# Half of a mixture-of-experts sum moved to the matrix engine, and the first expert tiles issued in another order

## What was changed

In the last stage, tiles with an even number stay with DVE. The odd ones go to PE: ACT writes, for each rank and odd tile, a 128x128 fp32 matrix with the tile's 128 weights on the diagonal (`diag`, a ring of 8, L2227 of the changed kernel), PE multiplies it with the results (fp32, 256 columns, L2369) and accumulates the four ranks of a tile in one PSUM bank, and DVE adds the x rows from `rows` to that (L2294). ACT then issues the 16 stores in the order of the tiles, as before.

In the ramp: the load of the packed weights is issued after the second tile's load and no longer after the fourth's; ACT splits them at steps 1 (two), 2 and 3 and no longer at 2 and 3 (two each); of the low parts, GpSimd makes numbers 1 and 3 and DVE numbers 0 and 2; the last four x tiles (`sum_last` in place of the last `add_shared`) are spread over DVE's steps 0, 1 and 4.

```diff
@@ -1938,8 +1938,17 @@
                     low(st, dst, n)
 
         groups(body)
-        for i in range(TPG):
-            add_shared(NG - 1, i, (NG - 1) % 2)
+
+    def sum_last(dve, i):
+
+        p, t = i % 2, LG * TPG + i
+        dve.wait_ge(S["fc2"], NB * NG)
+        dve.wait_ge(S["x4"], t - 1)
+        nc.vector.scalar_tensor_tensor(sh[:, p, :], outs[LG % 2][i // 2][:, (i % 2) * E:(i % 2) * E + E], sgate[:, t:t + 1],
+                                       gb[:, :], ALU.mult, ALU.mult).then_inc(S["sh"], 1)
+        dve.wait_ge(S["sh"], t + 1)
+        dve.wait_ge(S[f"x_in{i}"], 16 * NG)
+        nc.vector.tensor_tensor(x4[:, i, :], sh[:, p, :], x4[:, i, :], ALU.add).then_inc(S["x4"], 1)
 
     def tensor(pe):
         def ranks(tiles):
@@ -2043,7 +2052,7 @@
         groups(body)
         for b in range(NB - SKEW, NB):
             second_product(NG - 1, b, (NG - 1) % 2)
-    done = dict(S, store_last=store_last, needed=needed, wda=wda, pieces=NX + NX // 2)
+    done = dict(S, store_last=store_last, sum_last=sum_last, needed=needed, wda=wda, pieces=NX + NX // 2)
     return Stage(sync, gpsimd, scalar, vector, tensor, done)
 
 
@@ -2079,7 +2088,10 @@
     QUARTER = NT // 4
     s_ys = [[sem(f"c_ys{k}_{q}") for q in range(4)] for k in range(TOPK)]
     s_sum = [sem(f"c_sum{k}") for k in range(TOPK)]
-    SUMMED = range(NT)
+    s_diag, s_used, s_mixed, s_last = sem("c_diag"), sem("c_used"), sem("c_mixed"), sem("c_last")
+    SUMMED, MIXED = range(0, NT, 2), range(1, NT, 2)
+    DIAGS = 8
+    diag = nc.alloc_sbuf_tensor_at("diag", [P, DIAGS, P], F32, offset=home["s_x4"])
     s_out = sem("c_out")
     flat = [w[:, :, :, :].rearrange("p k e n -> p k (e n)").bitcast(F32) for w in wgu[0:2]]
     assert NT * E <= (NX - TOPK + 1) * GU
@@ -2088,6 +2100,7 @@
     res = dram["results"][0:N * TOPK, :].rearrange("(t p k) e -> k p t e", k=TOPK, p=P)
     out_tiles = out.rearrange("a (t p) e -> (a t) p e", p=P)
     t_bank, gu_bank, hT_bank, y_bank = bank[0:2], bank[2:4], bank[4:6], bank[6:8]
+    mixed_bank = bank
     dispatched = dram["dispatched"]
     NCH = 4
     LAG = 4
@@ -2126,7 +2139,7 @@
                 wait(sp, s_sent[r % YR], sent(j - XR, r))
                 row = sp.value_load(tile_row[0:1, bass.ds(j, 1)], min_val=0, max_val=EMPTY + (NX - 1) * P)
                 sp.dma_start(xe[r][:, 0:E + 1], dispatched[bass.ds(row, P), 0:E + 1]).then_inc(s_in[r], 16)
-            if isinstance(j, int) and j == 3:
+            if isinstance(j, int) and j == 1:
                 sp.dma_start(rows[:, :, 0:E], io["expert_rest"]).then_inc(s_down, 16)
             if isinstance(j, int) and j == 7:
                 before["store_last"](sp)
@@ -2152,6 +2165,10 @@
     def gpsimd(pool):
         pool.wait_ge(before["weighed"], 1)
         nc.gpsimd.memset(hx[:, :, :], 0.0).then_inc(S["zero"], 1)
+        for n in (1, 3):
+            pool.wait_ge(S["w_hi"], n + 1)
+            st, dst = chunk(n)
+            nc.gpsimd.tensor_tensor(dst[TROWS:P], st[TROWS:P], dst[TROWS:P].bitcast(F32), ALU.subtract).then_inc(S["w_lo"], 1)
 
         def send(j, r):
             pool.wait_ge(S["y"], per(1, j))
@@ -2193,16 +2210,26 @@
 
         def body(j, r, live):
             if live(0): high_x(j, r % 2)
+            if isinstance(j, int) and j == 1:
+                high_w(0)
             if live(1): silu(j - 1, (r - 1) % 2)
             if live(2): high_h(j - 2, r % 2, (r - 2) % 4)
-            if isinstance(j, int) and j in (2, 3):
-                high_w(2 * j - 4)
-                high_w(2 * j - 3)
+            if isinstance(j, int) and 1 <= j < NCH:
+                high_w(j)
 
         pipeline(nc.scalar, body)
 
-        for t in SUMMED:
-            act.wait_ge(s_sum[TOPK - 1], t + 1)
+        act.wait_ge(S["x4_in"], 16)
+        for k in range(TOPK):
+            for n, t in enumerate(MIXED):
+                c = k * len(MIXED) + n
+                wait(act, s_used, c - DIAGS + 1)
+                nc.scalar.activation(diag[:, c % DIAGS, :], ident[:, :], ACT.Identity, scale=weights[:, k, t:t + 1]).then_inc(s_diag, 1)
+        for t in range(NT):
+            if t in MIXED:
+                act.wait_ge(s_last, t // 2 + 1)
+            else:
+                act.wait_ge(s_sum[TOPK - 1], t // 2 + 1)
             act.dma_start(out_tiles[t, :, :], acc[:, t, :]).then_inc(s_out, 16)
         act.wait_ge(s_out, 16 * NT)
 
@@ -2239,12 +2266,18 @@
 
         def body(j, r, live):
             if live(0): low_x(j, r % 2)
+            if isinstance(j, int) and j == 0:
+                before["sum_last"](dve, 0)
+            if isinstance(j, int) and j == LAG:
+                before["sum_last"](dve, 2)
+                before["sum_last"](dve, 3)
             if live(1): product(j - 1, (r - 1) % 2)
             if live(2): low_h(j - 2, r % 2, (r - 2) % 4)
-            if live(LAG): result(j - LAG, (r - LAG) % XR)
+            if isinstance(j, int) and j == 1:
+                before["sum_last"](dve, 1)
             if isinstance(j, int) and j in (2, 3):
                 low_w(2 * j - 4)
-                low_w(2 * j - 3)
+            if live(LAG): result(j - LAG, (r - LAG) % XR)
 
         pipeline(nc.vector, body)
 
@@ -2256,6 +2289,9 @@
                     dve.wait_ge(s_sum[k - 1], n + 1)
                 nc.vector.scalar_tensor_tensor(acc[:, t, :], ys[k][:, t, :], weights[:, k, t:t + 1],
                                                acc[:, t, :] if k else rows[:, t, 0:E], ALU.mult, ALU.add).then_inc(s_sum[k], 1)
+                if k == TOPK - 1:
+                    dve.wait_ge(s_mixed, n + 1)
+                    nc.vector.tensor_tensor(acc[:, t + 1, :], mixed_bank[n][:, 0:E], rows[:, t + 1, 0:E], ALU.add).then_inc(s_last, 1)
 
     def tensor(pe):
         pe.wait_ge(before["tiles"], 3)
@@ -2313,11 +2349,28 @@
             if isinstance(j, int) and j == LAG:
                 pe.wait_ge(S["w_lo"], NCH)
                 pe.wait_ge(before["w_lo"], before["pieces"])
+                pe.wait_ge(before["sh"], NT - 2)
+            if isinstance(j, int) and j == LAG + 1:
                 pe.wait_ge(before["sh"], NT)
             if live(LAG): down(j - LAG, (r - LAG) % XR, expert((r - LAG) % XR))
             if live(2): transpose_h(j - 2, r % 2)
 
         pipeline(nc.tensor, body)
+
+        for k in range(TOPK):
+            for n, t in enumerate(MIXED):
+                c = k * len(MIXED) + n
+                if k == 0 and n == 0:
+                    pe.wait_ge(S["h_lo"], EUSED)
+                if k == 0 and n == 6:
+                    pe.wait_ge(S["y"], EUSED)
+                pe.wait_ge(s_diag, c + 1)
+                pe.wait_ge(s_ys[k][t // QUARTER], 16)
+                mm = nc.tensor.matmul(mixed_bank[n][:, 0:E], diag[:, c % DIAGS, :], ys[k][:, t, :], start=(k == 0), stop=(k == TOPK - 1))
+                if k < TOPK - 1:
+                    mm.then_inc(s_used, 1)
+                else:
+                    mm.then_inc(s_mixed, 1)
 
     return Stage(sync, gpsimd, scalar, vector, tensor, S)
 
```

## What the kernel has to compute

```python
shared = silu_mul(x @ shared_gate_up.T) @ shared_down.T * sigmoid(x @ shared_gate_vec.T)
probs  = softmax(x @ gate_w.T); w, idx = top_k(probs, 4); w = w / w.sum()
for e in range(16):                      # experts, 176 hidden features each
    sparse += silu_mul(x @ w_gu[e].T) @ w_d[e].T * combine[:, e]
out = x_before + gb * (shared + sparse)
```

## Baseline

| what | value |
|---|---|
| median of three runs | 615.84 us |
| lowest, highest | 612.86, 618.54 us |
| the profiled execution, its own time | 613.34 us |
| its span in the trace | 611.5 us |
| granted TensorE clock, mean share of full | 0.961 |
| busy PE, DVE, ACT, POOL | 531.6, 472.2, 282.1, 328.7 us |
| expert stage, from the first transposition to the last down product | 404.5 to 580.2 us |
| sum and stores of the last stage | 582.3 us to the end |

### Its profile

The page is one execution under the profiler, slowest core; times in us unless marked ns, Lnnn a source line. Parts: engine busy times, 40 slices in busy tenths (PEclk is TensorE's granted clock), DMA queues, the critical chain, the costliest instruction groups (busy, mean ns, idle before and its releaser), DMA issues.

```text
span 611.5 us, 14625 instructions
## 1 busy us (share of the span) xinstructions
PE 531.6 (87%) x4151; PEld 464.3 (76%) x4152; DVE 472.2 (77%) x1202; ACT 282.1 (46%) x696; POOL 328.7 (54%) x402
## 2 busy tenths in 40 slices
PE   4879899999988999997799899977999999999800
PEld 1567677888877988896676778866999999999700
DVE  3688989889743699888886887757777777777697
ACT  3455555565455664553325446425444444444300
POOL 2357777777756463725477778601444444444510
PEclk9999999999999999999799999988999999999955
DMA  8521122222500521212339966666644444445954
GB/s 302 188 73 61 49 84 57 74 86 84 179 1 1 147 78 45 78 50 86 119 99 376 346 190 212 190 198 203 188 123 138 121 129 132 125 131 179 376 186 137
DMA packets 68696, 85.93 MB, mean 141 GB/s; under 512 B 10688, under 2 KB 59712, under 8 KB 68640
## 3 DMA queue, kind: packets, MB, share of 16 engines
q1 hardware_dynamic: 58480, 63.34, 33.8%
q0 software_dynamic: 6864, 18.88, 8.5%
q10 hardware_dynamic: 3296, 3.03, 1.5%
HBM read 53.72 MB, written 29.40 MB: 136 GB/s over the span
## 4 chain that ended last, share of the span: by engine, by line
PE 38%; DVE 8%; issue 4%; ACT 1%; DMA 1%; SPq 0%; DVEq 0%; ACTq 0%; POOLq 0%
PE bank L2286 13%; PE bank L1988 7%; PE bank L2304 4%; PE bank L2006 4%; PE bank L2306 3%; PE bank L2270 3%; PE bank L2296 3%; DVE wda_lo L2257 2%; DMA results<-yb,xe 1%; ACT s_a_hi L1710 1%; DVE s_a_lo L1845 1%; DVE hid L1836 1%; DVE sh L1855 0%; DVE wdt L2213 0%; DVE hid L1838 0%
## 5 line engine op out<-in xcount | busy, mean ns | idle before, releaser
L2159 POOL DMA_INDIRECT results<-yb,xe x79 | 76.0, 961 | 111.9 <-DVE yb L2238 107.9
L1649 POOL DMA_INDIRECT dispatched<-rows,slot x64 | 67.6, 1056 | 18.8 <-issue 12.7
L2286 PE MATMUL bank<-wgu_hi,xT_hi 128*128 x158 | 59.3, 375 | 5.9 <-DVE xT_lo L2219 5.9
L2232 DVE TENSOR_TENSOR e_hT_lo<-bank,e_hT_hi 128x256 fp32r<-128x256 f32 x79 | 33.5, 425 | 33.2 <-ACT e_hT_hi L2192 31.5
L2286 PE MATMUL bank<-wgu_hi,xT_lo 128*128 x158 | 51.8, 328 | 0.0
L2286 PE MATMUL bank<-wgu_lo,xT_hi 128*128 x158 | 51.8, 328 | 0.0
L758 DVE TENSOR_TENSOR probs<-bank,causal 128x512 f32<-128x512 f32 x64 | 39.7, 683 | 12.4 <-PE bank L948 12.4
L2192 ACT CAST e_hT_hi<-bank 128x256 fp32r<-128x256 f32 x79 | 29.5, 373 | 41.5 <-PE bank L2296 40.9
L2187 ACT ACTIVATE e_sg<-bank 128x176 f32<-128x176 f32 x79 | 25.1, 318 | 49.8 <-PE bank L2286 49.8
L613 POOL TENSOR_TENSOR orms<-omse,neghalf 128x16 f32<-128x16 f32 x16 | 47.1, 2946 | 0.3
L1988 PE MATMUL bank<-h3T_hi,wsg_hi 128*128 128x512 f32 x88 | 36.9, 419 | 3.9 <-PEq L149 1.7
(11 more groups left out here) (244 smaller groups left out, 1865.2 us busy)
## 6 DMA issues: line engine op xcount, KB each, us to landing
xe<-dispatched SPq DMA_DIRECT2D x79, 128.5 KB, 2.1
trig<-t_trig SPq DMA_DIRECT2D x16, 512.0 KB, 3.7
wgu_raw<-expert_gu SPq DMA_DIRECT2D x16, 352.0 KB, 8.9
xt<-L_attn_x SPq DMA_DIRECT2D x32, 128.0 KB, 3.2
wgu_hi<-results SPq DMA_DIRECT2D x8, 512.0 KB, 8.6
wgu_lo<-results SPq DMA_DIRECT2D x8, 512.0 KB, 7.1
dispatched<-fill SPq DMA_DIRECT2D x4, 520.0 KB
x_rows<-h_all SPq DMA_DIRECT2D x16, 128.0 KB, 2.0
```

The source lines that it names most:

```text
L1649: pool.indirect_dma_start(out=dram["dispatched"], out_offset=bass.IndirectOffsetOnAxis(ap=slot[:, k, t:t + 1], axis=0), in_=rows[:, t, :], ...
L2159: pool.indirect_dma_start(out=dram["results"], out_offset=bass.IndirectOffsetOnAxis(ap=xe[r][:, E:E + 1].bitcast(INT), axis=0), in_=yb[:, ...
L2232: nc.vector.tensor_tensor(hT[1][:, q, :], hT_bank[p][:, 0:2 * P], hT[0][:, q, :].bitcast(F32), ALU.subtract).then_inc(S["h_lo"], 1)
L2286: mm = nc.tensor.matmul(gu_bank[p][:, 0:GU], xT[xn_][:, p, k, :], wgu[wn][:, k, e, :], start=(k == 0 and i == 0), stop=(k == KB - 1 and i ...
```

## Timing with the edit

Run time went down by 1.2%.

The changed kernel takes 606.59 us (median of 4 runs, 604.90 to 608.98) against 614.35 us before in the same session (4 runs, 612.60 to 618.54): a ratio of 0.9875, 95% interval 0.9836 to 0.9913. The forecast was 604.5 us, with a range of 600.0 to 611.5. The profiled execution took 604.9 us with a span of 603.1 us, against 613.34 and 611.5 us before.

A forecast was written before the change was run, and what follows sets the result against it. PE bounds the experts; only the end (DVE's sums, then ACT's stores) and the ramp are not set by PE. 613.34 - 9.5 - 0.3 = 603.5 us, placed halfway to the median at 604.5 us; range 600.0 to 611.5 us.

The forecast's parts named there:

- The last stage, -9.5 us: End of the kernel: DVE does 32 fewer sums, so rank 3 and the first store come 9.5 us earlier.
- The pitch of the fp32 products: Last stage on PE: 0.43 us per 256-column product at full clock; at 0.86 us the gain is nothing.
- The diagonals: Last stage on ACT: 32 diagonals at about 0.35 us, at most 0.50, ready ahead of PE, costed at nothing.
- The first store: Last stage: leaves at about 592.3 instead of 601.84, then 16 stores paced by issuing.
- the load is there since 589.2: Last stage: the fourth rank's first load lands at 589.2, before DVE can start that rank at 591.84.
- PE's margin: Last stage: rank 3's first product ends at 590.9, DVE wants it at 592.3, so PE has 1.4 us to spare.
- the first rival: Last stage: the clock falls to half, products take 0.86 us, 613 to 615 us in all, no change; chance 0.10.
- The ramp, -0.3 us: Ramp into the expert stage: earlier packed load and shared low parts gain 0.3 us; bounds -2.5 to +1.5 us.
- the overlap of the last two low parts: Ramp: DVE's and GpSimd's last subtractions run together, one stretched by 0.54 us, both there at 420.3.
- Late loads, cost 0: Expert stage: tile 16's load, behind the x rows, lands at 442.5 before PE wants it at 444.5; costed at nothing.
- The second rival: Expert stage: tile 16 or x stores late, PE waits 1 to 3 us at about 444; 606 to 609 us; chance 0.15.
- The sum: Whole kernel: 613.34 - 9.5 - 0.3 = 603.5 us by the profiled time, moved halfway to the median: 604.7, rounded to 604.5 us.

The follow-up runs named there:

- e6: Changed kernel with the odd tiles' eight stores issued by SP instead of ACT: 605.98 us, ratio 0.9860 against the kernel before.
- e1: Kernel before with only the last stage changed (odd tiles' sums on PE), ramp as before: 605.40 us, ratio 0.9851 against the kernel before.
- e11: Changed kernel with rank 0's eight fp32 products computed twice: 609.54 us, ratio 0.9899 against the kernel before.
- e2: Kernel before with only the ramp changed, all 64 sums on DVE: 615.55 us, ratio 1.0023 against the kernel before.
- e3: Changed kernel with all four low parts on DVE, none on GpSimd: 606.44 us, ratio 0.9882 against the kernel before.
- e4: Changed kernel with the packed weights' load back behind the fourth tile load: 610.01 us, ratio 0.9912 against the kernel before.
- e10: Changed kernel with the packed load in four parts, odd tiles' stores on SP, all low parts on DVE: 601.57 us, ratio 0.9784 against the kernel before.

## Review

### Why the prediction was right, step by step

**The last stage, -9.5 us: right in size and in mechanism.** The end moved from 31.33 to 21.80 us after the last down product. The pitch of the fp32 products was put at 0.43 us, from half of a 512-column product at full clock, and it is 0.43 (7.07 us for 16, the last one's tail included). The diagonals were put at 0.35 us and take 0.31 (2.45 us for 8) as long as there is a free place; behind that ACT goes at PE's pace, which the forecast did not have. They cost nothing, but ACT's last one is out only 1.1 us ahead of the first store (581.77 + 10.33 = 592.10 against 593.21). The first store was forecast 10.3 us after the last scaling and comes after 10.4; the stores are paced by issuing, 0.50 us each, as said, and e6 proves it by taking that pace away. e1 shows that this term is the whole gain. Over all profiles with one queue and no added products the term is 8.4 to 9.5 us (31.1 and 31.3 against 21.8 to 22.7), so the forecast stands at the upper end of what was measured. **What was off:** "the load is there since 589.2" did not stay so. The loads are issued 4.9 us after the last scaling rather than 3.7, and PE waited for three of the four. And PE's margin was thin, as forecast (1.4 us): with 3.5 us more on PE in e11 the end moved by 1.3 to 1.5.

**The clock** stayed at 1.00 (580:590, changed kernel) although the last down products have gaps between them: the first rival (0.10) did not occur. e11 added eight more fp32 products and the clock stayed too.

**The ramp, -0.3 us: the sign is not confirmed, the rule of the Trainium skill was right.** The steps up to the splits came out closely: load landed by 410.59 (forecast 410.65), PE idle for 3.04 us until 410.96 (forecast 4 us, until 411), GpSimd's subtractions 2.55 and 2.36 us (forecast 2.2 to 2.6). The step that failed is the overlap of the last two low parts. I charged it 0.54 us by the pair in the earlier trace rows, and put both parts at 420.3; they were there at 420.82, and the first down product came at 421.05. I misread that pair. The timeline of the kernel before has GpSimd's instruction beside it:

```profile
253.51 1.18 POOL L1181 TENSOR_TENSOR res<-res,xt 128x256 f32<-128x256 f32 x1
```

It ended at 254.69, and DVE's, issued at 254.01, ended at 255.24, 0.55 us behind it; alone it takes 0.69. So DVE had waited until GpSimd's was through. The 0.54 us is no fixed price of a pair but what was left of the other engine's instruction, and in the ramp that is up to 2.36 us. The page of the Trainium skill "SBUF — State Buffer", section "Who interferes with whom", says that a DVE instruction with two SBUF inputs and a GpSimd one that reads SBUF exclude each other for the whole instruction, and gave 421.0 here; the trace agrees in both orders: DVE takes 3.14 us behind GpSimd's 2.36 in the changed kernel, GpSimd 3.20 us behind DVE's 1.22 in e2. It also says that the order of issue decides which of the two is blocked, and the same two executions show that. Counted from the memset the new ramp costs 0.3 to 1.0 us (25.49 and 26.14 against 25.15), and e2's ratio, 1.0023 [0.9991, 1.0054], leaves no gain of over 0.6 us. What I had not counted is the clock behind the ramp: 424 to 426 us still ran at 0.64, a mixture of the two levels (1.2 and 2.4 GHz), instead of 1.00. Since 420 to 422 us in exchange ran at 1.00 instead of 0.62, it cost little: the next tile's transposition came at 425.54 instead of 425.14, 0.40 us later, of which 0.22 us are the first down product's.

**Late loads, cost 0: right for the changed kernel, but not by the steps that I gave.** Two of them failed. First, I had SP held behind the x rows for 10.0 us, and tile 16's load issued at 440.4 and landed in 2.1 us. The x rows went out at 432.32 (forecast 430.4), tile 16's load at 433.88, 1.6 us behind them, and it took 9.7 us to land, at 443.5; PE transposed the tile at 445.47. That the load was there about when forecast (442.5) is luck. By the code SP's wait ahead of that load is for the scatter of tile 0, which freed the buffer, and not for the x rows; in the kernel before this scatter, issued at 424.66, stood behind them. Second, the resource was rightly named (the 2 MB of x rows), the victim was not: it is GpSimd's scatters, which get nothing while the 2 MB move, and DVE's scaling of the tile that needs their buffer next. The second profile of the changed kernel shows the start of it (DVE waits 0.37 us at 440.67 and 1.0 us in all, PE 0.2), e3 has 1.50 us on DVE and 1.06 on PE, e4, with the x rows issued 2.7 us later, 2.69 and 2.25, and e10 1.87 and 1.43. The second rival (0.15) was thus near. The profile before could have told me: between 424 and 429 us q1 moved 1.68 MB and q0 nothing, with two scatters issued. I looked along SP's queue only.

**The sum.** Against the profile before: stage start -0.1, ramp +0.3, middle +0.9, tail -9.5, together -8.4 us: 603.1 us of span. The +0.9 was in nobody's forecast and is no effect that these runs can show: the middle part varies by 3 us between two executions of one kernel. The forecast of 604.5 us was the sum of 603.5 moved halfway to the median of the runs before, and the median came out at 606.59. By the medians the run time fell by 7.8 us where 9.8 were forecast. Of the 2.0 us between, the ramp accounts for 0.6 to 1.3 (+0.3 to +1.0 instead of -0.3) and the last stage for 0 to 1.1; the rest is within what the middle part varies by.

### What to carry to other kernels

When two engines share a chain, look for the row that ends last and for its cheapest neighbour: here the gain was exactly the work taken off DVE ahead of its last rank, and the pace behind it went to the queue that issued the stores. A second engine helps only if both can run at once; test the pair in both orders before giving it half of the work, and read from a slow pair when the other instruction ended, not only how much longer this one took. And a big load delays what comes behind it, on other queues too, so split it, put each part where its consumer needs it, and count the scatters among those that wait.

### What the runs showed of the hardware that I had not expected

- A 2 MB load starves other transfers, also those of another queue: in e4, from 436 to 440 us, q0 moved nothing although GpSimd had issued three scatters (435.28, 437.27 and 439.27), and a 128 KB tile load took 11.8 us (2.2 us just ahead of it). With the load in four parts of 0.5 MB the first split began 1.1 us after the first transposition (e10) instead of 6.4 us (410.59 - 404.23).
- GpSimd's subtraction of 64 partitions by 1024 columns takes 2.36 us alone, DVE's 1.18 us, and the later of the two waits for the earlier one's end (3.14 and 3.20 us). The pair of the earlier trace rows, which cost DVE only 0.54 us, is the same thing: GpSimd's instruction had 0.68 us left (254.69 - 254.01).
- fp32 products with a new 128x128 diagonal each keep 0.43 us for 256 columns at a granted clock of 1.00, half of what L885's 512 columns take: the weights cost no time of their own here.
- The stretch of the program in which nothing was changed, from the first down product to the last, took from 159.3 to 163.4 us in 14 profiles. Two things in it can be read: the clock, which in its first 10 us was granted at 0.85 (before) down to 0.70 (e4 and e5), an estimated 1.5 to 3.0 us of lost work (15% to 30% of them), and PE's waits for a low part that a scatter held up, 1.1 to 2.2 us in e3, e4 and e10. For the two profiles of the changed kernel the clock (0.83 and 0.75) makes 0.8 of the 3.15 us; the rest remains open.
